# A decoder layer: token numbers sent as a 129th column of the dispatched rows, batch 1's dispatch in its own PSUM bank, six result buffers

**Profile.** One profiled execution on the slowest core, in us unless ns is written; L12 is line 12 of the kernel. 1 busy time (PEld: TensorE's weight loads), 2 busy tenths in 40 slices (PEclk: granted clock), 3 DMA queues, 4 the chain that ended last, 5 costly groups with the idle time before them and its releaser, 6 DMA issues.

```text
span 455.9 us, 9687 instructions
## 1 busy us (share of the span) xinstructions
PE 396.8 (87%) x3635; PEld 320.9 (70%) x3656; DVE 289.1 (63%) x748; ACT 224.9 (49%) x561; POOL 137.5 (30%) x202
## 2 busy tenths in 40 slices
PE   6788999999999999999999899997869999499820
PEld 3465666666666668666999667996868989399710
DVE  7579888878888786644864246313467546237936
ACT  3632775665666667356000352205566767258500
POOL 8100424464456252000000000624034765213230
PEclk9799999999999999999999999999889999779955
DMA  5773253221101000100000006730444795646020
GB/s 154 221 229 83 56 124 114 71 83 32 26 27 46 5 3 1 59 1 1 1 0 1 1 0 164 236 105 2 142 149 136 228 188 83 203 141 195 14 77 23
DMA packets 42638, 39.08 MB, mean 86 GB/s; under 512 B 10978, under 2 KB 37711, under 8 KB 42592
## 3 DMA queue, kind: packets, MB, share of 16 engines
q1 hardware_dynamic: 40048, 35.92, 28.2%
q0 software_dynamic: 1984, 2.13, 1.5%
q10 hardware_dynamic: 560, 0.40, 0.4%
HBM read 29.48 MB, written 9.75 MB: 86 GB/s over the span
## 4 chain that ended last, share of the span: by engine, by line
PE 68%; DVE 17%; ACT 8%; issue 5%; DMA 2%; SPq 0%; POOLq 0%; DVEq 0%; ACTq 0%
PE bank L1549 8%; DVE neg_max L1079 8%; PE duo L1501 6%; PE bank L1797 5%; PE bank L1534 5%; PE duo L1875 5%; PE duo L1797 4%; PE bank L1894 4%; PE duo L1705 3%; PE bank L1875 3%; PE duo L1505 2%; PE duo L1651 2%; PE bank L1466 2%; ACT gate L783 2%; PE duo L1603 2%
## 5 line engine op out<-in xcount | busy, mean ns | idle before, releaser
L703 ACT ACTIVATE probs<-bank 128x512 f32<-128x512 f32 x160 | 87.7, 600 | 47.6 <-PE bank L1534 46.7
L1079 DVE TENSOR_REDUCE neg_max<-duo 128x2 f32<-128x1024 f32 (+2 forms) x96 | 96.6, 1036 | 12.7 <-PE duo L1505 12.6
L890 POOL TENSOR_SCALAR_AFFINE_SELECT probs<-probs 128x512 f32<-128x512 f32 x64 | 40.4, 635 | 98.7 <-ACT probs L703 98.6
L923 POOL DMA_INDIRECT results<-z,owner x30 | 31.6, 1055 | 73.9 <-DVE z L1295 59.5
L910 POOL DMA_INDIRECT slots<-x_both,slots_i x16 | 15.8, 986 | 105.2 <-DVE slots_i L1259 100.6
L1280 DVE SCALAR_TENSOR_TENSOR hidden<-gate,gelu 128x512 f32<-128x512 f32 x30 | 20.7, 691 | 36.6 <-PE bank L1894 23.4
L1549 PE MATMUL bank<-probs,v_now 128*32 128x128 f32 (+2 forms) x896 | 41.3, 322 | 0.0
L1875 PE MATMUL duo<-rows_T,w_ring 128*128 128x128 f32 x240 | 33.3, 298 | 7.7 <-issue 6.6
L1875 PEld LDWEIGHTS duo<-rows_T,w_ring 128*128 128x128 f32 x240 | 31.7, 213 | 8.1 <-issue 6.8
L1175 DVE TENSOR_REDUCE xneg<-duo 128x3 f32<-128x462 f32 (+1 forms) x48 | 27.0, 582 | 14.7 <-PE duo L1653 14.4
L1894 PE MATMUL bank<-wo_all,hidden 128*128 x240 | 34.8, 292 | 0.0
(11 more groups left out here) (253 smaller groups left out, 808.5 us busy)
## 6 DMA issues: line engine op xcount, KB each, us to landing
w_ring<-in_Wig SPq DMA_DIRECT2D x30, 512.0 KB
stacks<-scratch SPq DMA_DIRECT2D x16, 128.0 KB, 2.1
wo_all<-in_Wo_e SPq DMA_DIRECT2D x4, 512.0 KB, 5.7
slots<-x SPq DMA_DIRECT2D x2, 960.0 KB, 5.0
scratch<-early SPq DMA_DIRECT2D x6, 256.0 KB, 4.1
gathered<-results SPq DMA_DIRECT2D x4, 260.0 KB, 4.4
scratch<-x SPq DMA_DIRECT2D x4, 256.0 KB, 2.4
x_both<-scratch SPq DMA_DIRECT2D x32, 32.0 KB, 1.8
```

The lines of the kernel that those rows point to most:

```text
L703: nc.scalar.activation(to, source, ACT.Exp).then_inc(S["exp_done"], 1)
L890: nc.gpsimd.affine_select(out=blocks, in_=blocks, compare_op=ALU.is_ge, fill=0.0, base=0, pattern=[[0, QT], [1, P]], channel_multiplier=-1 ...
L923: nc.gpsimd.indirect_dma_start(results[b], bass.IndirectOffsetOnAxis(owner[:, b, t:t + 1], 0), z[:, n % Z_RING, :], None, bounds_check=2 * ...
L1079: nc.vector.tensor_reduce(neg_max[:, s % 2, heads[0]:heads[-1] + 1, qt], source, AX.X, ALU.max, negate=True).then_inc(S["slot_free"], 1)
```

**Old kernel.**

| stretch | what runs | PE busy | DVE busy | granted PE clock | DMA share |
|---|---|---|---|---|---|
| 0 to 250 | attention, cross-attention of batch 0 | 233.27 | 185.74 | 0.99 | 0.21 |
| 320 to 330 | tiles 2 and 3, batch 1's x2 | 8.71 | 3.98 | 0.83 | 0.52 |
| 330 to 340 | tiles, batch 1's expert choice | 5.97 | 7.08 | 0.95 | 0.54 |
| 370 to 380 | tiles 15 to 17 | 9.45 | 4.82 | 1.00 | 1.04 |
| 390 to 400 | tiles 19 and 20 | 5.05 | 1.55 | 0.68 | 0.88 |
| 400 to 410 | tiles 20 to 23 | 10.00 | 4.17 | 0.81 | 0.40 |
| 430 to 440 | last tiles | 3.60 | 6.71 | 0.73 | 0.13 |
| 440 to 456 | gather, combine, store | 0.00 | 7.43 | 0.50 | 0.18 |

**Task.**

```python
x = layernorm(x + attention(x))
x = layernorm(x + cross_attention(x, ctx))
probs = softmax(x @ Wr + br)
topw, topi = top_k(probs, 2); topw = topw / sum(topw)
# of each expert e:
h = gelu(x @ Wi_e + bi_e) * sigmoid(x @ Wg_e + bg_e)
r = x + (h @ Wo_e + bo_e)
y_e = (r - mean(r)) / sqrt(var(r) + eps) * gamma_e + beta_e
x = layernorm(x + sum over the two picked e of topw_e * y_e)
```

**Modification.**

- The slot rows are 129 wide. Column 128 holds the token's number plus one, which GpSimd writes into the x2 rows (and, plus 512, into a second copy of them for the second choice) ahead of the scatter. After the rows are loaded VectorE works out the owner list from that column (zero means empty). The list in HBM, its fill, its 16 indirect writes and its two loads are gone.
- Batch 1's side work writes to bank 1 and stands at fixed tiles, most of it one tile later; the waits on the turned rows' copies are gone, the slot count's matmuls stand behind `down`, and the gate weights are worked out three tiles after the choice.
- The result ring has six buffers for four, and batch 0's combination starts at tile 21 for 24.

```diff
-ROWS_T_BANK, DOWN_BANK = 2, [6, 7]
-Z_RING = 4
+SIDE_BANK, ROWS_T_BANK, DOWN_BANK = 1, 2, [6, 7]
+Z_RING, XW = 6, D + 1
-LOGITS_TILE, PICK_TILES, SLOTS_TILE, TILE_MAP_TILE, BIAS_TILE = 2, (3, 4), 5, 6, 8
-SCATTER_AFTER, OWN_AFTER = 4, (3, 5, 7, 9)
-BETA_TILES = [(9, 10, 11, 12), (18, 19, 20, 21)]
-GATHER_AFTER, COMBINE_TILE = GT + 3, GT + 9
+X2T_TILE, LOGITS_TILE, EXP_TILE, PICK_TILES, SLOTS_TILE, TILE_MAP_TILE, GATES_TILE, BIAS_TILE = 2, 3, 3, (4, 5), 6, 7, 9, 10
+SCATTER_AFTER, OWNER_TILE = 4, GT
+BETA_TILES = [(11, 12, 13, 14), (16, 17, 18, 19)]
+COMBINE_TILE = 21
...
@@ SyncE
                 if n == ROWS_LOAD:
                     load_rows(1)
-                if n == OWNER_LOAD:
-                    load_owners(1)
...
@@ GpSimd
+            def second_copy(b):
+                own = slice(b * QT, (b + 1) * QT)
+                pool.wait_ge(S["x2_ready"], b + 1)
+                nc.gpsimd.tensor_copy(x2_second[:, own, 0:D], x2[:, own, :]).then_inc(S["second_copied"], 1)
+            second_copy(0)
             pool.wait_ge(S["slots_ready"], 1)
-            for t in range(QT):
-                scatter(0, t)
-            pool.wait_ge(rows_loaded[0][1], 16)
-            for t in range(QT):
-                own(0, t)
+            scatter(0, 0)
+            pool.wait_ge(S["second_copied"], 1)
+            scatter(0, 1)
+            second_copy(1)
             for n in range(TILES):
                 store_result(n)
                 if n == SCATTER_AFTER:
                     pool.wait_ge(S["slots_ready"], 2)
-                    for t in range(QT):
-                        scatter(1, t)
-                if n - SCATTER_AFTER in OWN_AFTER:
-                    own(1, OWN_AFTER.index(n - SCATTER_AFTER))
+                    scatter(1, 0)
+                    pool.wait_ge(S["second_copied"], 2)
+                    scatter(1, 1)
...
@@ VectorE
+            def read_owners(b):
+                for n in range(2):
+                    dve.wait_ge(rows_loaded[b][n], 16)
+                number, far = spread[:, 0:GT], spread[:, GT:2 * GT]
+                link(nc.vector.tensor_scalar(far, slot_rows[b][:, :, D], 0.0, float(1 << 20), ALU.is_equal, ALU.mult))
+                link(nc.vector.scalar_tensor_tensor(out=number, in0=slot_rows[b][:, :, D], scalar=-1.0, in1=far, op0=ALU.add, op1=ALU.add))
+                nc.vector.tensor_copy(owner[:, b, :], number).then_inc(S["owner_ready"], 1)
...
             for n in range(1, TILES + 2):
+                if n == LOGITS_TILE:
+                    take_logits(1)
+                if n == PICK_TILES[0]:
+                    pick_first(1)
+                if n == PICK_TILES[1]:
+                    pick_second(1)
+                if n == SLOTS_TILE:
+                    take_slots(1)
                 if n < TILES:
                     gated(n)
-                if n in (LOGITS_TILE, SLOTS_TILE) + BETA_TILES[0] + BETA_TILES[1]:
-                    dve.wait_ge(S["xT_copied"], n + 3)
...
@@ TensorE
                 side_work(n)
                 if n + 2 < TILES:
                     turn_rows_of(n + 2)
-                if n == 1:
+                if n == X2T_TILE:
                     turn_x2(1)
                 if n >= 2:
                     down(n - 2)
+                if n == SLOTS_TILE:
+                    pe.wait_ge(S["gate_exp_in"], NB)
+                    prefix(1)
```

More of the change, by code:

```diff
@@ L82 @@
 UP_BANK = [(0, 3), (4, 5)]
-ROWS_T_BANK, DOWN_BANK = 2, [6, 7]
-Z_RING = 4
+SIDE_BANK, ROWS_T_BANK, DOWN_BANK = 1, 2, [6, 7]
+Z_RING, XW = 6, D + 1
 W_RING = 4
-ROWS_LOAD, OWNER_LOAD, RESULTS_LOAD = 15, 19, 22
-LOGITS_TILE, PICK_TILES, SLOTS_TILE, TILE_MAP_TILE, BIAS_TILE = 2, (3, 4), 5, 6, 8
-SCATTER_AFTER, OWN_AFTER = 4, (3, 5, 7, 9)
-BETA_TILES = [(9, 10, 11, 12), (18, 19, 20, 21)]
-GATHER_AFTER, COMBINE_TILE = GT + 3, GT + 9
+ROWS_LOAD, RESULTS_LOAD = 15, 22
+X2T_TILE, LOGITS_TILE, EXP_TILE, PICK_TILES, SLOTS_TILE, TILE_MAP_TILE, GATES_TILE, BIAS_TILE = 2, 3, 3, (4, 5), 6, 7, 9, 10
+SCATTER_AFTER, OWNER_TILE = 4, GT
+BETA_TILES = [(11, 12, 13, 14), (16, 17, 18, 19)]
+COMBINE_TILE = 21
 MAX_SLOTS = [(3, (0, 1)), (3, (2, 3)), (0, (0, 1, 2, 3)), (2, (0, 1)), (2, (2, 3)), (1, (0, 1, 2, 3))]
@@ L172, in cut @@
             return v.rearrange(f"p ({' '.join(names)}) -> p {' '.join(names)}", **sizes)
-        columns = sb("columns", [P, 2 * P + NE + 2])
+        columns = sb("columns", [P, 2 * P + NE + 2 + 2 * QT])
         ident = cut(columns, 0, P)
@@ L181, in decoder_layer @@
         row_id = cut(columns, 2 * P + NE + 1, 1)
+        token_id = cut(columns, 2 * P + NE + 2, 2, QT)
         rows_bc = sb("rows_bc", [P, 4 * HD + 2 * NE + D + QT + NE * NE + 2 * GT])
@@ L202, in decoder_layer @@
         v_all = sb("v_all", [P, STEPS, QT, 16])
-        x2_both = sb("x2_both", [P, 2 * T])
+        x2_both = sb("x2_both", [P, NT * XW + T])
         head_inv = sb("head_inv", [P, 2 * QT * GH])
         head_val = sb("head_val", [P, 2 * QT * GH, 8])
-        x2 = cut(x2_both, 0, NT, D)
-        x2T = cut(x2_both, 1024, T)
+        x2_rows = cut(x2_both, 0, NT, XW)
+        x2 = x2_rows[:, :, 0:D]
+        x2T = cut(x2_both, NT * XW, T)
         neg_max = sb("neg_max", [P, 2, GH, QT])
@@ L237, in decoder_layer @@
         slots_i = sb("slots_i", [P, NB, 2, QT], I32)
-        row_ids = sb("row_ids", [P, 2 * QT + GT], I32)
         owner = sb("owner", [P, NB, GT], I32)
@@ L254, in decoder_layer @@
         sb("bias_end", [P, 2 * F - NB * 2 * FT * GT])
-        late_rows = sb("late_rows", [P, GT, D])
+        late_rows = sb("late_rows", [P, GT, XW])
         gathered = [sb(f"gathered{b}", [P, QT, 2, ZW]) for b in range(NB)]
@@ L258, in decoder_layer @@
         z = sb("z", [P, Z_RING, ZW])
-        sb("probs_end", [P, 10240 - 4 * 2 * F - GT * D - NB * 2 * QT * ZW - QT * P - Z_RING * ZW])
+        sb("probs_end", [P, 10240 - 4 * 2 * F - GT * XW - NB * 2 * QT * ZW - QT * P - Z_RING * ZW])
         pr = [cut(probs, 5120 * n, GH, HEAD_COLS) for n in range(2)]
@@ L281, in decoder_layer @@
         w_ring = sb("w_ring", [P, W_RING, 2 * F])
-        sb("w_end", [P, (2 * NE - W_RING) * 2 * F])
+        x2_second = sb("x2_second", [P, NT, XW])
+        sb("w_end", [P, (2 * NE - W_RING) * 2 * F - NT * XW])
         wo_all = sb("wo_all", [P, NE, FT, D])
@@ L285, in decoder_layer @@
         sb("rows_end", [P, 2 * P])
-        first_rows = sb("first_rows", [P, GT, D])
+        first_rows = sb("first_rows", [P, GT, XW])
         slot_rows = [first_rows, late_rows]
@@ L316, in rest_values @@
             return vblock[:, NB - 1 - b, VW // 2:].rearrange("p (g j d) -> p g j d", g=XH // RH, j=RH)
-        alone_homes = [x2_both[:, :], k_late[:, :]]
+        alone_homes = [x2_both[:, 0:2 * T], k_late[:, :]]
         k_alone = [cut(home, T * n, T).bitcast(BF16).rearrange("p (g t) -> p g t", g=GH) for home in alone_homes for n in range(2)]
@@ L324, in decoder_layer @@
         bank += [ctx.enter_context(nc.psum_tensor(f"bank{n}", [P, TB], F32))[:, :] for n in range(4, 8)]
-        slots = [nc.dram_tensor(f"slots{b}", [GT * P, D], F32, kind="Internal").ap() for b in range(NB)]
-        owners = [nc.dram_tensor(f"owners{b}", [GT * P, 1], I32, kind="Internal").ap() for b in range(NB)]
+        slots = [nc.dram_tensor(f"slots{b}", [GT * P, XW], F32, kind="Internal").ap() for b in range(NB)]
         results = [nc.dram_tensor(f"results{b}", [2 * TB, ZW], F32, kind="Internal").ap() for b in range(NB)]
@@ L346, in decoder_layer @@
             "gate_exp_in", "gate_exp", "both_ready", "prefix_ready", "slots_ready", "tiles_ready", "xT_ready", "xT_copied",
-            "rest_ready", "z_ready", "gatesT_ready", "gatesT_copied", "beta_ready", "beta_added", "bias_split", "ids_loaded", "owners_filled",
+            "rest_ready", "z_ready", "gatesT_ready", "gatesT_copied", "beta_ready", "beta_added", "bias_split", "ids_set", "owner_ready", "second_copied",
             "squared", "squares_summed", "x1_counted", "x1_rooted", "pool_step", "proj_added", "final_scales",
@@ L355, in decoder_layer @@
         scattered = [sem(f"scattered{b}") for b in range(NB)]
-        owned = [sem(f"owned{b}") for b in range(NB)]
-        owner_loaded = [sem(f"owner_loaded{b}") for b in range(NB)]
         rows_loaded = [[sem(f"rows_loaded{b}{n}") for n in range(2)] for b in range(NB)]
@@ L419, in dispatch_home @@
         def dispatch_home(b):
-            return bank[ROWS_T_BANK][:, 2 * D:3 * D] if b else bank[0][:, 0:D]
+            return bank[SIDE_BANK][:, 2 * D:3 * D] if b else bank[0][:, 0:D]
         def gates_home(t):
-            return bank[ROWS_T_BANK][0:NE, 2 * D + P * (t % 2):2 * D + P * (t % 2 + 1)]
+            return bank[SIDE_BANK][0:NE, 2 * D + P * (t % 2):2 * D + P * (t % 2 + 1)]
         def beta_home(t):
-            return bank[ROWS_T_BANK][:, 2 * D + D * (t % 2):2 * D + D * (t % 2 + 1)]
+            return bank[SIDE_BANK][:, 2 * D + D * (t % 2):2 * D + D * (t % 2 + 1)]
         def bias_home(b):
             at = TB - 2 * FT * GT if b else D
```

(74 more changed lines are left out.)

**After the run.** Change in run time: -4.4%.

The changed kernel took 435.31 us (median of four runs, 433.61 to 437.30) against 455.77 us for the kernel before on the same chip: a ratio of 0.9564, 95% interval 0.9501 to 0.9626, so 20.5 us faster. The span of the profiled execution went from 455.9 to 433.9 us, 22.0 us less; the two traces are compared on that.

The account below looks back on a forecast made before the run. TensorE was taken to set the pace in the expert loop, about 3.1 us a tile, except where held up. Gains of 6.4 + 4 + 4 + 1.5 less 1 make 15 us, so about 441 us, from 433 to 451.

Parts of the forecast that it names:

- The list: SyncE's stand at batch 1's owner list load: without it, 6.4 us of gap before tile 20 and 4 us of low clock gained.
- Batch 1's side work: Expert choice (4.0 us) and x2 (3.1 us) held TensorE; moved behind ready work, 4 of 7.1 us counted as gain.
- The end: TensorE waited 3.6 us for normalised results during batch 0's combination on VectorE; three tiles earlier gives perhaps 1.5 us.
- New work: VectorE's three small owner operations for each batch and GpSimd's second copies: about 1 us cost on the path.
- The last 17 us: From gather to store at the kernel's end: claimed to stay as they are.
- The strongest way to a slower end: Later slot numbers delay batch 1's rows; tiles 15 and 16 wait, some 18 us: 460 us; chance of slower 0.05.

**Why the prediction was right, and where it was too small.**

It forecast 441 us, from 433 to 451; 435.31 us was measured. The main cause is that three holds on TensorE in the expert loop are gone: SyncE's stand (its wait in the queue) before the owner list, side work of batch 1 ahead of its data, and VectorE's backlog at the end. With these three put back in the changed kernel, and its new rows, bank and six result buffers kept, it ran at 0.9984 of the kernel before (0.9946 to 1.0022); the change as a whole was at 0.9564. That holds for the sum: in the profile with all three put back, some 2.4 us more than before went to late rows of batch 1 and 3.0 to the tiles up to 7, and some 2.1 less to the gap at tile 20 and the low clock behind it, so the rest of the change isn't shown to be worth nothing.

- **The list, forecast 6.4 us of gap and 4 of low clock.** Right in both. From tile 19 to 22 the loop gained 12.0 us. 6.4 are the gap. The two tiles behind it took 5.80 us for 11.62, at a granted clock that had been 0.50 from 395 to 400 us and 0.61 from 400 to 405; 1.8 of that difference are matmuls for the experts' beta that moved ahead of these tiles, so 4.0 are the low clock. That it came out at the forecast's 4, which was twice the loss of one tile's matmuls, is partly luck: with a wait put back the same tiles lost 2.8. A wait put back in SyncE's queue at that point, with no list, cost 7.7 us: tile 20's weight block went out at 382.66 us instead of 370.31, and the gap was there again (5.86 us, then 3.75 us for 16 matmuls that take 1.79). Moving the list's load three weight blocks later in the kernel before, with two more result buffers, gained 6.9 us. The Trainium skill says, of DMAs issued by GpSimd, that DMA engines don't wait on semaphores and that a wait happens on the issuing sequencer before dispatch ("DMA: Bandwidth & Descriptors", Anatomy of one DMA); the trace agrees for SyncE's queue, with a DMA share of 0.03 in the 10 us before that gap.
- **Batch 1's side work, forecast 4 us of 7.1.** Too small, and this is the step that failed. The reason given was that batch 1's rows must still arrive by tile 13 and their scatter would start no earlier. But the scatter's first write started at 342.3 us instead of 350.0: what ends earlier in front of it moves the dispatch as well. That the rows limit the gain was right. The loop gained 9.9 us up to tile 7, more than the two waits, for tile 2's matmuls no longer run at low clock (2.01 us for 3.48), and the rows' turn stood behind the same wait. Then 4.2 us were given back from tile 13 to 19: 1.9 are matmuls for the experts' beta that moved there, and some 2.3 are batch 1's rows, which became a wait (1.0 us at their turn, tile 14's matmuls at 3.41 us); 0.8 to 1.1 in profiles where tile 14 kept the clock up. This isn't the price of TensorE's lead alone: the last write of the scatter also landed later behind its issue, 3.4 us for 2.3. What is left of the gain, some 7.6 us, is more than the 7.1 us of the two waits, where 4 were forecast. Putting the side work back to its old places, in the new bank, cost 6.5 us and brought back both waits, 4.0 and 3.1 us.
- **The end, forecast 1.5 us.** Too small: 3.7 us less from tile 29 to the last result, about 3 net of 0.6 us lost from tile 22 to 29. With the combination alone put back to tile 24 the stretch took 11.56 us again for 7.83; the kernel's time rose by 1.5 us, within its uncertainty.
- **New work, forecast to cost 1 us.** The work named there does not show: VectorE's three owner operations for batch 0 took 0.93 us in all, each second copy 0.6 us on GpSimd, and no wait of TensorE in the trace names either. What shows is a cost that the forecast left out, the scatter's last write landing 1.1 us later behind its issue, on the chain to batch 1's rows. That it is of the forecast's size is luck.
- **The last 17 us, forecast to stay.** 17.5 before, 17.8 after.
- **The strongest way to a slower end, late rows of batch 1 with 18 us of waiting.** The mechanism exists, at 1.0 us of wait and one tile at low clock; it limits the gain and does not reverse it.

What the bank of its own, the six buffers and the absent list traffic are worth in the changed kernel by themselves is not settled: no run took away the bank or the buffers alone. The eight indirect writes of batch 1's list, added to the changed kernel without any load or stand, cost 1.8 us, which their interval doesn't tell from nothing, though the trace shows a weight block 2.4 us late. After nearly the same gap the low clock cost 4.0 us in the kernel before and 2.8 with the wait put back: it fell 1.3 us ahead of the gap's end in the one and 4.5 us ahead of it in the other, and was over sooner there. What sets where in a gap it falls, no run shows.

**What to carry to other kernels.**

A load that waits for something late belongs in the issuing queue behind everything that is needed sooner, or should not exist; look at what the queue had behind it, not at the load's size. When the order of an engine's work puts a matmul ahead of its data, moving it behind work that is ready can gain more than the wait at that place, since the clock stays up and later stages start earlier (here 9.9 us by tile 7); part of it goes again to the dependence that ends last next (here some 2.3 us to batch 1's rows), so look for that one. Price each part by putting it back alone, and all together to see whether anything is left.

**What the runs showed of the hardware that was not expected.**

Eight indirect writes of 128 single numbers each, 4 KB in all, together with the weights and results under way filled the DMA engines: with them added a stretch of 10 us ran at a share of 0.98 and 168 GB/s, without them at 0.56 and 186. In the window from 355 to 385 us the result stores landed after 10.1 us at the median for 3.6, and a 512 KB weight block after 9.6 us for 3.5. The Trainium skill ("DMA: Bandwidth & Descriptors", Specifications) says that transfers under 512 B don't reach line rate, since the engine reads, modifies and writes; the falling rate agrees, the mechanism no run here shows.

A gap of 5.86 us in TensorE's work cost another 2.8 us in the two tiles behind it (8.63 us for 5.80 from tile 20 to 22), at a granted clock of 0.50 from 385 to 390 us, its lower level of 1.2 GHz; in the kernel before, after a gap of 6.42 us, the two tiles lost 4.0 us (11.62 us, 1.8 of them matmuls that now stand in earlier tiles). The Trainium skill ("TensorE: Matmul & The Clock Gate", What's actually happening) calls the lower level the default, which activity lifts; the traces agree in that every such fall in the expert loop comes in or behind a wait of TensorE; some waits brought none, as one of 2.40 us with the list's writes added.

The last of a scatter's eight indirect writes, 128 rows each, landed 2.3 us after its issue in both kernels with rows of 512 bytes, and 3.4 to 4.9 us after it in all six with rows of 516. Whether the width, the second source buffer or the other transfers under way make the difference, no run here separates.
